# Attention and experts on eight cores: fewer warm-up matmuls, and the identity and both parts of x made by GpSimd

**Trace summary.** How to read it: one execution, slowest core, us unless ns; L and a number is a source line. 1 busy time by engine, 2 the same in 40 slices (tenths; PEclk the granted TensorE clock), 3 DMA queues, 4 the chain that set the end, 5 groups by cost and what they waited for, 6 DMA issues and landing times.

```text
span 127.5 us, 3001 instructions; the slowest of 8 cores (126.8 to 127.7 us)
## 1 busy us (share of the span) xinstructions
PE 121.1 (95%) x1151; PEld 61.2 (48%) x1151; DVE 103.2 (81%) x154; ACT 94.7 (74%) x185; POOL 68.3 (54%) x106
## 2 busy tenths in 40 slices
PE   5999999899989999999999999999999999999990
PEld 1359787377566554333323232424333233348980
DVE  6498887899998999999899899889889952447171
ACT  4049866945466767999999999999899999990000
POOL 8300369894699499689697194089949120000000
PEclk9999999999999999999999999999999999999999
DMA  2999999630089881010010001012010010012002
GB/s 69 225 290 300 310 344 372 213 90 15 3 267 217 259 292 40 3 41 5 0 41 0 5 0 41 5 41 81 4 46 0 0 46 0 28 43 78 18 3 82
DMA packets 9741, 12.49 MB, mean 98 GB/s; under 512 B 1136, under 2 KB 7040, under 8 KB 9472
## 3 DMA queue, kind: packets, MB, share of 16 engines
q1 hardware_dynamic: 9584, 12.24, 32.0%
q10 hardware_dynamic: 144, 0.07, 0.2%
HBM read 9.41 MB, written 2.89 MB: 97 GB/s over the span
## 4 chain that ended last, share of the span: by engine, by line
PE 79%; DVE 13%; ACT 3%; issue 1%; ACTq 1%
PE psum L949 23%; PE psum L922 14%; DVE unit_max L724 12%; PE psum L896 10%; PE psum L972 6%; PE psum L778 5%; PE psum L934 5%; PE psum L821 3%; PE psum L849 2%; ACT probs L577 2%; PE psum L906 2%; PE psum L808 1%; PE psum L786 1%; PE psum L796 1%; PE psum L840 1%; PE psum L909 1%
## 5 line engine op out<-in xcount | busy, mean ns | idle before, releaser
L724 DVE TENSOR_REDUCE unit_max<-psum 128x2 f32<-128x1024 f32 (+1 forms) x74 | 75.3, 1073 | 4.6 <-PE psum L896 4.1
L577 ACT ACTIVATE probs<-psum 128x512 f32<-128x512 f32 (+1 forms) x119 | 65.6, 641 | 2.3 <-PE psum L922 2.1
L949 PE MATMUL psum<-probs,v_aug 128*32 128x256 f32 x512 | 37.2, 388 | 0.1
L896 PE MATMUL psum<-k_stack,q_stack 51*128 51x512 bf16 x128 | 25.2, 380 | 0.6 <-ACT gu L544 0.6
L922 PE MATMUL psum<-q_stack,k_stack 51*128 51x512 bf16 x128 | 24.6, 384 | 0.5 <-DVE unit_max L724 0.4
L949 PEld LDWEIGHTS psum<-probs,v_aug 128*32 128x32 f32 x512 | 11.9, 108 | 17.2 <-ACT probs L577 6.5
L922 PEld LDWEIGHTS psum<-q_stack,k_stack 51*128 51x128 bf16 x128 | 6.4, 93 | 19.3 <-ACT probs L577 8.5
L417 POOL CAST neg_parts<-neg_max 128x8 bf16<-128x8 f32 x8 | 1.8, 219 | 20.2 <-DVE neg_max L731 20.2
L896 PEld LDWEIGHTS psum<-k_stack,q_stack 51*128 51x128 bf16 x128 | 7.8, 93 | 9.9 <-issue 3.4
L543 ACT ACTIVATE gate<-psum 128x256 f32<-128x256 f32 x10 | 3.8, 384 | 9.4 <-PE psum L934 8.1
L934 PE MATMUL psum<-x_high,w_gu_high 128*128 128x256 f32 x32 | 9.8, 305 | 0.7 <-ACT gu L544 0.6
(11 more groups left out here) (105 smaller groups left out, 148.6 us busy)
## 6 DMA issues: line engine op xcount, KB each, us to landing
gu<-wgu SPq DMA_DIRECT2D x10, 256.0 KB, 8.0
w_dn<-wdn SPq DMA_DIRECT2D x1, 1280.0 KB, 8.2
res<-x SPq DMA_DIRECT2D x4, 256.0 KB, 5.1
xn<-weights_by_expert SPq DMA_DIRECT2D x1, 1024.0 KB, 6.7
heads_out<-heads SPq DMA_DIRECT2D x8, 128.0 KB, 1.9
q_stack<-q_stacks SPq DMA_DIRECT2D x6, 96.0 KB, 4.7
k_stack<-k_stacks SPq DMA_DIRECT2D x12, 48.0 KB, 4.0
spread_all<-spread SPq DMA_DIRECT2D x1, 384.5 KB, 8.8
```

Of the source, the lines that this page charges most:

```text
L577: act.activation(probs[:, i % PSLOTS, part * BLK:(part + n) * BLK], psum[:, bank:bank + n, :].rearrange("p b n -> p (b n)"), ACT.Exp, scal ...
L724: nc.vector.tensor_reduce(unit_max[:, g % 2, a * OT + qt, part:part + n, kh], psum[:, bank:bank + n, :], AX.X, ALU.max).then_inc(max_done, 1)
L896: last = nc.tensor.matmul(pb((PLACE["max", m] + e) % RING), q_stack[rows, p, t, a, qt * P:(qt + 1) * P], k_stack[rows, p, kh * BLK:(kh + 1 ...
L949: last = nc.tensor.matmul(pb(COLLECT)[h * VW:(h + 1) * VW, 0:OWN], v_aug[:, v // 2 * 2 + e, kt, :], probs[:, i % PSLOTS, h * OWN:(h + 1) * ...
```

**Timings so far.**

| what | value |
|---|---|
| median time, slowest core | 129.82 us (129.79 to 143.69, 3 runs) |
| profiled execution's own time | 129.63 us |
| spans of its eight cores | 126.8 to 127.7 us |
| busy, slowest core (core 6) | PE 95%, DVE 81%, ACT 74%, POOL 54% of the span |
| chain that ended last | PE 79%, DVE 13%, ACT 3% |
| granted clock | 1.00 on every core |

**Computes.**

```python
# x: (2, 1024, 256); 32 query heads of 8, 8 key/value heads; 8 experts, top 2
xn = layernorm(x)
# attention
Q, K, V = rope(xn @ Wq.T), rope(xn @ Wk.T), xn @ Wv.T      # K, V repeated 4 times over the heads
probs = softmax(einsum('bqhd,bkhd->bhqk', Q, K) / sqrt(8))
attn = einsum('bhqk,bkhd->bqhd', probs, V) @ Wo.T
# experts
shared = (silu(xn @ shared_gate) * (xn @ shared_up)) @ shared_down
route = softmax(xn @ router_w); combine = its two largest, else 0
y_e = (silu(xn @ w_gate_e) * (xn @ w_up_e)) @ w_down_e     # e = 0..7
out = x + attn + shared + sum_e combine_e * y_e
```

**Modification.** The warm-ups go from 20 to 14, the dummies after the first transposes from six to five. The identity is no longer loaded over ACT's queue (64 KB) but made by GpSimd from a memset and an affine_select. `x_high` is made by GpSimd rather than by ACT, after DVE's last normalised row; `x_low` follows it there, as before. ACT goes from the copy of transposed chunk 0 straight to the root of chunks 1 to 3.

```diff
-WARM = 20
-FILL = 6
+WARM = 14
+FILL = 5
@@ block.sync
-            at = P + EXP * EXP
+            at = EXP * EXP
-            sp.dma_start(earlier[:, :], tables[:, P:at]).then_inc(earlier_in, 16)
+            sp.dma_start(earlier[:, :], tables[:, 0:at]).then_inc(earlier_in, 16)
@@ block.gpsimd
+            pool.memset(ident[:, :], 1.0).then_inc(ones_set, 1)
+            pool.wait_ge(ones_set, 1)
+            pool.affine_select(ident[:, :], ident[:, :], [[-1, P]], ALU.is_equal, 0.0, base=0, channel_multiplier=1
+                               ).then_inc(ident_made, 1)
             pool.memset(v_aug[:, :, :, :], 1.0).then_inc(filled, 1)
             pool.memset(neg_parts[:, :, :, :, :].bitcast(F32), 0.0).then_inc(filled, 1)
             pool.memset(k_stack[:, 1:PAIRS, :].bitcast(F32), TWO_ONES).then_inc(filled, 1)
 
+            pool.wait_ge(xn_by_vector, CHUNKS + 1)
+            pool.wait_ge(turned_kept, 1)
+            pool.tensor_copy(x_high[:, :, :], xnT[:, :, 0:OWN]).then_inc(x_rounded, 1)
             pool.wait_ge(x_rounded, 1)
-            pool.wait_ge(xn_by_vector, CHUNKS + 1)
             pool.tensor_tensor(x_low[:, :, :], xnT[:, :, 0:OWN], x_high[:, :, :].bitcast(F32), ALU.subtract).then_inc(x_split, 1)
@@ block.scalar
-            act.dma_start(ident[:, :], tables[:, 0:P]).then_inc(ident_in, 16)
             act.wait_ge(small_set, 2)
             act.activation(small[:, 1:2], small[:, 0:1], ACT.Sqrt)
             root(0)
             normalise_odd(0)
             keep_turned(0)
-            act.wait_ge(turned_kept, 1)
-            act.activation(x_high[:, :, :], xnT[:, :, 0:OWN], ACT.Copy).then_inc(x_rounded, 1)
             root(1)
...
+            act.wait_ge(ident_made, 1)
             act.activation(ident_bf[:, :], ident[:, :], ACT.Copy).then_inc(ident_kept, 1)
@@ block.tensor
-            pe.wait_ge(ident_in, 16)
+            pe.wait_ge(ident_made, 1)
@@ host
-        tables = np.concatenate([np.eye(P, dtype=f), earlier, *q_rotation, *k_rotation], 1)
+        tables = np.concatenate([earlier, *q_rotation, *k_rotation], 1)
```

More of the change, by code:

```diff
@@ L191, in ffn_attention @@
         x_in = [sem(f"x_in{c}") for c in range(CHUNKS)]
-        ident_in, w_qk_in, rot_q_in, rot_k_in, w_vr_in = (
-            sem("ident_in"), sem("w_qk_in"), sem("rot_q_in"), sem("rot_k_in"), sem("w_vr_in"))
+        ones_set, ident_made = sem("ones_set"), sem("ident_made")
+        w_qk_in, rot_q_in, rot_k_in, w_vr_in = (
+            sem("w_qk_in"), sem("rot_q_in"), sem("rot_k_in"), sem("w_vr_in"))
         earlier_in, w_dn_in, w_o_in = sem("earlier_in"), sem("w_dn_in"), sem("w_o_in")
```

**Forecast.** The slowest core was taken to bound the kernel: core 6 gains about 0.75 us, core 2 only 0.2 to 0.3, so the slowest moves from 127.7 to about 127.1 and the time to 129.2 us, range 128.4 to 130.0.

**After the run.** Run time went down by 0.53%.

The changed kernel takes 129.12 us (median of 14 runs, 128.70 to 129.53) against 129.81 for the kernel before (14 runs): ratio 0.9947, 95% interval 0.9933 to 0.9961. That is 0.69 us, inside the predicted 128.4 to 130.0 and 0.08 us from the 129.2 named. The range also holds the 129.8 of the kernel before, so only the nearness to 129.2 says something. One of the 14 runs of the kernel before took 143.69 us, at least 10% above all others, and is left out of the ratio. The spans of its eight cores run from 126.6 to 127.2 us; before, 126.8 to 127.7.

What follows compares the result with a forecast made beforehand.

Steps and rivals of the forecast that it cites:

- Front gains reach the end: First 13 us: what is gained there reaches the end; core 1 starts its main loop 0.64 us earlier, span 0.9 shorter.
- The sum: Whole kernel: core 6 gains about 0.75 us, core 2 0.2 to 0.3; slowest core from 127.7 to about 127.1 us.
- The warm-ups: PE's start on core 6: 20 end at 8.63 us, fourteen near 7.3, so transposes start about 1.3 us earlier.
- The copy on ScalarE: Core 6, ACT's root waits behind the 0.63 us copy; without it and with earlier transposes, about 0.75 us earlier.
- The missing transfer: Core 2, where x arrives late: without the 64 KB identity load its time falls by 0.2 to 0.3 us.
- The weights of the Q projection: Core 6: weights land near 9.5 us against the projection's start at 10.19, so it gains only 0.7 us.
- GpSimd's idle room: GpSimd has room: both parts of x done by about 15 us, their reader runs after 26.
- The clock: Rival: PE falls to its lower clock rate, losing some 2.7 us, giving 132.5; slower by over 2% had chance 0.04.

**Why the prediction was right in its time, and where its steps were off.**

**The main cause.** The kernel became 0.69 us faster because two things at its front came earlier: with 14 warm-ups for 20, their end on TensorE, by 1.3 us (8.17 to 6.87, mean of eight cores), and, without the 64 KB load of the identity beside it, x, so that VectorE's statistics of chunks 1 to 3 were ready 0.43 us sooner (9.65 to 9.22). Both hold ScalarE's square root for these chunks, which moved from 10.02 to 9.25 us. Before, the root started 0.56 to 0.90 us after the statistics on four cores, since ScalarE was still at the copies behind the first transposes, and at once on the other four; now ScalarE sits waiting for the statistics on all eight. So 0.34 us of the 0.77 came from TensorE and ScalarE no longer being late (10.02 - 9.65 before, 9.25 - 9.22 after), and 0.43 from x.

On those four cores the root was not the only late link: TensorE's own queue was as late. In the kernel before, the chain of core 6 stays on TensorE from the first warm-up to the main loop (start, length, engine, tile, line; L778 are the warm-ups, L786 transposes, L856 the dummies, L796 the projection to Q, L896 the main loop):

```profile
1.51 7.12 PE psum L778 x20
8.62 0.44 PE psum L786 x4
9.06 1.29 PE psum L856 x6
10.35 1.73 PE psum L796 x8
12.08 0.84 PE psum L821 x8
12.93 1.33 PE psum L786 x12
...
22.24 1.06 PE psum L849 x4
23.30 0.37 PE psum L896 x2
```

The main loop started there 14.62 or 14.63 us after the last warm-up ended. With 20 warm-ups and the copy moved to GpSimd it started 14.61 to 14.66 us after it on three cores, though their root came within 0.1 us of the statistics. Fewer warm-ups shorten both ways; moving the copy shortens only one.

What each part is worth, timed against 129.75 for the kernel before:

| identity | warm-ups | high part of x on | time, us | ratio |
|---|---|---|---|---|
| loaded | 20 + 6 | ScalarE | 129.75 | 1 |
| loaded | 14 + 5 | ScalarE | 129.28 | 0.9971 |
| made | 20 + 6 | ScalarE | 129.51 | 0.9990 |
| made | 14 + 5 | ScalarE | 129.09 | 0.9950 |
| made | 14 + 5 | GpSimd (the change) | 129.12 | 0.9947 |
| made | 20 + 6 | GpSimd | 129.68 | 0.9995 |
| loaded | 14 + 5 | GpSimd | 129.52 | 0.9982 |

Fewer warm-ups bring 0.42 to 0.56 us, the identity made on the chip 0.19 to 0.40, and the copy taken off ScalarE nothing: the three pairs that differ in it alone differ by -0.03, -0.17 and -0.24 us, never to its favour, though none of the three is clear of the uncertainty by itself. For the identity only the 0.40 stands clear of the uncertainty by itself: the interval of the kernel with only the identity made reaches 1.0003. Whether the first two simply add up is not settled: the intervals of the ratios reach 0.0009 to 0.0018 to each side, 0.1 to 0.2 us.

**Front gains reach the end: right.** The prediction said that what is gained at the front reaches the end. The spans end 104.3 us after the start of the main loop before and 104.4 after, so what the front wins stays won.

**The sum: partly luck.** The prediction took 0.75 us off core 6 (127.7) and 0.2 to 0.3 us off core 2 (127.5). That leaves core 2 the slowest at 127.2 to 127.3, not at the 127.1 that was named, and would have put the time at 129.3 to 129.4. It also took core 2's late x for a property of that core. In the changed kernel core 2 had its statistics 0.95 us sooner (10.22 to 9.27), and the latest statistics were on core 2 before, on core 3 in the changed kernel, on core 1 with the identity loaded again and on core 6 with the unread transfer. So a gain forecast for one core cannot be read on that core.

**The warm-ups: right in direction.** The prediction had 14 of them end near 7.3 us on a core where 20 ended at 8.63. They end between 6.07 and 7.34, and on four cores of eight TensorE then sits idle for 0.29 to 0.91 us until ScalarE's normalised row of chunk 0 is there; before, that happened on one.

**The copy on ScalarE: the step that failed.** The prediction put the root's delay on one core partly on the 0.63 us copy and said that without it and with earlier transposes the root moves by 0.75 us. The root did move by 0.77 us on average, but the copy had no share in that which the runs can show. With the copy put back on ScalarE the changed kernel took 129.09 us, and the root came 0.05 us after the statistics: once the transposes are early, the copy fits into ScalarE's wait. With 20 warm-ups, moving it did not help either, 129.51 with the copy on ScalarE and 129.68 with it on GpSimd. There the root does follow the statistics sooner without the copy, 0.05 us instead of 0.60 on average, but TensorE's own queue reaches the second transposes no earlier, as the 14.61 us above show.

**The missing transfer: right in kind, under-sized.** The prediction expected x 0.2 to 0.3 us earlier without the 64 KB load of the identity, and gave no working for it. Over eight cores each, the statistics were ready at 9.65, 9.65, 9.64 and 9.48 us in four kernels that moved 64 KB more beside x (the kernel before, the identity loaded again, an unread transfer of the same size, and only the warm-ups cut) and at 9.22, 9.31, 9.39 and 9.14 in four that did not. The means are 9.61 and 9.27, so 0.34 us, each kernel by one execution. The unread transfer points to the traffic and not the identity: with it in the changed kernel the statistics came at 9.64, as with the identity loaded, and the time went from 129.12 to 129.51 us.

**The weights of the Q projection: a miss of little weight.** The prediction put their landing at 9.5 us, which would let the projection start 0.7 us earlier on core 6. It starts between 8.47 and 9.27 us, because these weights land earlier too: 5.6 to 6.6 us after their issue, 6.2 to 7.5 before. On seven cores it is not at the head of the path, as the second transposes follow the normalised rows. On core 7 TensorE sat waiting 0.65 us for them, until 9.27, and the main loop started 13.29 us after the root instead of the usual 13.16.

**GpSimd's idle room: half the truth.** The prediction put both parts of x on GpSimd at no cost. Both parts of x are ready by 14.3 us (15 was forecast), and their reader does not wait. But the prediction looked only at who waits for GpSimd. The subtraction for the low part now runs 0.6 us later against VectorE, beside the first sum of the rotation. Here are the two engines on core 0, first in the changed kernel, then in the kernel with the copy back on ScalarE (timelines):

```profile
12.16 0.61 POOL L368 CAST x_high<-xnT 128x512 fp32r<-128x512 f32 x1 [7.26 <-DVE xn L647]
...
12.86 1.29 POOL L370 TENSOR_TENSOR x_low<-xnT,x_high 128x512 fp32r<-128x512 f32 x1
...
13.32 1.10 DVE L662 TENSOR_TENSOR rope_a<-rope_a,rope_b 128x256 f32<-128x256 f32 x1
...
14.79 0.63 ACT L503 ACTIVATE parts<-rope_a 128x512 bf16<-128x512 f32 x1 [0.61 <-DVE rope_a L663]
```

```profile
12.34 1.28 POOL L368 TENSOR_TENSOR x_low<-xnT,x_high 128x512 fp32r<-128x512 f32 x1 [7.43 <-DVE xn L647]
...
13.41 0.49 DVE L662 TENSOR_TENSOR rope_a<-rope_a,rope_b 128x256 f32<-128x256 f32 x1
...
14.27 0.63 ACT L501 ACTIVATE parts<-rope_a 128x512 bf16<-128x512 f32 x1
```

The same sum of two 128x256 tiles takes 1.10 us instead of 0.49, and both end about 0.27 us after GpSimd's subtraction does (at 14.15 and 13.62). ScalarE then waits 0.61 us for it. The chain of core 3 in the changed kernel runs over this sum (1.09 us there). What it costs: from the root to the main loop most cores need 13.15 to 13.17 us with the high part on GpSimd and 12.98 to 13.04 with it on ScalarE, in all the kernels of the table (the others waited longer for a transfer or for TensorE); about 0.15 us of the front's gain is given back here. No run moved the subtraction alone, so that the whole 0.15 us is this collision is argued and not shown.

The Trainium skill, "SBUF — State Buffer", section "Who interferes with whom", says that a VectorE instruction with two SBUF inputs contends with a GpSimd instruction that reads SBUF. The trace agrees for this pair: the sum with both inputs in SBUF was held up to 1.10 us, while the products from PSUM before it took 0.68 us in both kernels, beside the same subtraction.

**The clock: the feared loss did not come.** The strongest rival was that with fewer warm-ups TensorE would fall back to 1.2 GHz, at a cost of 2.7 us (five microseconds at half rate, which would be 2.5). In the changed kernel the dummies behind the first transposes took 1.24 us for five on every core, against 1.46 for six before, also on every core, so 0.22 us for one more: the pace of 2.4 GHz. The warm-ups themselves began at half that pace, 0.43 us each, and reached the full one on some cores only with the last of them. The granted clock was 1.00 on six cores and at least 0.997 on the others. How few warm-ups would still do was not tried.

**What to carry to other kernels.**

Find the operation at which the early branches meet and list when each input of it is ready on every core, not on the slowest one of one profile: here the root had two late inputs, and bringing one alone forward gained 0.46 us (the warm-ups) or 0.24 us (x, at the edge of the uncertainty) of 0.69. Then look whether the queue of another engine ends just as late, as TensorE's did here: what shortens only one of two equal ways gains nothing. A small transfer that nobody waits for can still be paid for by the large one beside it, so here a constant that an idle engine makes in 0.5 us was cheaper than 64 KB over a queue. Before moving work to an idle engine, look not only at who waits for it but at what runs beside it at its new time, and ask whether the old place was in a wait anyway.

**What the runs showed of the hardware.**

- A TensorTensor of VectorE with both inputs in SBUF (128x256, f32) took 0.41 us alone (the second sum of the rotation) and up to 1.10 us when it started 0.83 us before a GpSimd subtraction of 128x512 ended.
- With 64 KB on ScalarE's queue beside x, as 128 rows of 512 B, the statistics on x were ready at 9.48, 9.65 and 9.65 us, as 32 rows of 2 KB at 9.64, and without it at 9.14 to 9.39 in four kernels (means of eight cores, one execution each).
- The moment at which the warm-up matmuls change from 0.43 to 0.21 us apart differs from core to core, so that 14 of them took between 4.50 and 5.77 us in one execution, and 20 between 5.97 and 7.23 before.
